# Weight folds in three bunches, loads reordered, and fewer unread products in a two-layer attention and expert kernel

## What was changed

The folds come in three bunches: all heads behind the first adjacency, all output pairs behind the second, all W_qr pairs behind the third. x is loaded in four batches from ScalarE's queue, ctx is the first load of SP's, and the large loads wait for the last batch of x. Up is loaded in two parts, six experts when the output folds are done and two when the W_qr transposes are; the rope tables go ahead of gate; the wait for down moves to its first use. The context transposes go batch by batch. Of the unread products, 16 become 6 before the last adjacency, 5 come at the start and 10 before the last hidden transposes; the second last tile's down product goes ahead of the last tile's transposes.

```diff
-HEADS_OF = (range(0, 6), range(6, 11), range(11, HEADS), ())
-PAIRS_OF = ((), (0, 1, 2), (3, 4, 5, 6), (7,))
+HEADS_OF = ((), range(HEADS), (), ())
...
         def _(sp):
-            sp.dma_start(w0q_sb[:, :], w0q).then_inc(S["w0_in"], 16)
+            sp.dma_start(ctx_sb, ctx.rearrange("b (h p) d -> p (b h) d", p=P)).then_inc(S["ctx_in"], 16)
             sp.dma_start(w0k_sb[:, :], w0k).then_inc(S["w0_in"], 16)
-            sp.dma_start(ctx_sb, ctx.rearrange("b (h p) d -> p (b h) d", p=P)).then_inc(S["ctx_in"], 16)
-            for h in range(2):
-                sp.dma_start(x_sb[:, 4 * h:4 * h + 4, :], x_v[:, 4 * h:4 * h + 4, :]).then_inc(S[f"x_in{h}"], 16)
...
+            sp.wait_ge(S[f"x_in{B - 1}"], 16)
             sp.dma_start(w1q_sb, w1q.rearrange("(h k) m -> k h m", k=HK)).then_inc(S["w1q_in"], 16)
             sp.dma_start(kcq_sb, kcq.rearrange("h k q -> k h q")).then_inc(S["kcq_in"], 16)
...
+            sp.wait_ge(S["a_ok"], HEADS)
+            sp.dma_start(gate_sb, gate_w.rearrange("e (c p) i -> p e c i", p=P)).then_inc(S["gate_in"], 16)
+            for name, e in (("m_ok", slice(0, 6)), ("wrT_ps", slice(6, E))):
+                sp.wait_ge(S[name], PAIRS)
+                sp.dma_start(up_sb[:, e], up_w[e].rearrange("e (c p) i -> p e c i", p=P)).then_inc(S["up_in"], 16)
...
         def _(act):
...
+            for b in range(B):
+                act.dma_start(x_sb[:, 2 * b:2 * b + 2, :], x_v[:, 2 * b:2 * b + 2, :]).then_inc(S[f"x_in{b}"], 16)
+                if b == 0:
+                    act.dma_start(w0q_sb[:, :], w0q).then_inc(S["w0_in"], 16)
...
         # ScalarE and VectorE before the first slot
-            act.wait_ge(S["up_in"], 16)
-            act.wait_ge(S["down_in"], 32)
+            act.wait_ge(S["up_in"], 32)
...
         def _(dve):
...
-            for t in range(T):
-                if t % 4 == 0:
-                    dve.wait_ge(S[f"x_in{t // 4}"], 16)
-                moments(t, "stat_ok")
+            for b in range(B - 1):
+                moments_in(b)
...
             for b in range(B):
                 top_k(b)
+                if b == 0:
+                    moments_in(B - 1)
...
         def _(pe):
...
+            pe.wait_ge(S["ident_ok"], 1)
+            for _ in range(5):
+                pe.matmul(ps[7][:, 0:P], ident[:, :], ident[:, :], start=True, stop=True)
...
+                if b == 2:
+                    pe.wait_ge(S["wo_in"], 16)
+                    pe.wait_ge(S["kckv_in"], 16)
+                    out_weights_T(0)
+                    for a in range(PAIRS):
+                        if a + 1 < PAIRS:
+                            out_weights_T(a + 1)
+                        out_weights(a)
+                if b == 3:
+                    pe.wait_ge(S["wkr_in"], 32)
+                    pe.wait_ge(S["wqr_in"], 16 * 12)
+                    fold_T(0)
+                    for a in range(PAIRS):
+                        if a + 1 < PAIRS:
+                            fold_T(a + 1)
+                        fold_weights(a)
                 if 0 < b < B - 1:
                     router(b - 1)
                 if b == B - 1:
-                    keep_running(16)
+                    keep_running(6)
                 adjacency_T(b)
...
-            pe.wait_ge(S["up_in"], 16)
-            pe.wait_ge(S["down_in"], 32)
+            pe.wait_ge(S["up_in"], 32)
...
                 if s:
                     pe.wait_ge(S["ys_ok"], s)
+                else:
+                    pe.wait_ge(S["down_in"], 32)
...
             down2(T - 3)
+
+            pe.wait_ge(S["silu2_ok"], T)
+            for _ in range(10):
+                pe.matmul(ps[0][:, 0:P], identb[:, :], identb[:, :], start=True, stop=True)
             hidden_T2(T - 2)
+            down2(T - 2)
             hidden_T2(T - 1)
-            down2(T - 2)
             down2(T - 1)
```

More of the change, by code:

```diff
@@ L189, in program @@
         psb = [ps[i].bitcast(BF16) for i in range(8)]
-        names = """x_in0 x_in1 ctx_in w0_in gam_in router_in rope_k_in wkr_in w1q_in kcq_in wo_in kckv_in
+        names = """x_in0 x_in1 x_in2 x_in3 ctx_in w0_in gam_in router_in rope_k_in wkr_in w1q_in kcq_in wo_in kckv_in
             gate_in up_in down_in zero_out ident_ok masks_ok kvr_ok ctxT_ps ctxT_ok g_ps g_ok uT_ps uT_ok
@@ L248, in _ @@
         def _(sp):
-            sp.dma_start(w0q_sb[:, :], w0q).then_inc(S["w0_in"], 16)
+            sp.dma_start(ctx_sb, ctx.rearrange("b (h p) d -> p (b h) d", p=P)).then_inc(S["ctx_in"], 16)
             sp.dma_start(w0k_sb[:, :], w0k).then_inc(S["w0_in"], 16)
-            sp.dma_start(ctx_sb, ctx.rearrange("b (h p) d -> p (b h) d", p=P)).then_inc(S["ctx_in"], 16)
-            for h in range(2):
-                sp.dma_start(x_sb[:, 4 * h:4 * h + 4, :], x_v[:, 4 * h:4 * h + 4, :]).then_inc(S[f"x_in{h}"], 16)
             sp.dma_start(krope[:, :, :, :], rope_k.rearrange("k (t p) j -> p k t j", p=P)).then_inc(S["rope_k_in"], 16)
             sp.dma_start(gam[:, 0:1], gamma.to_broadcast([P, 1])).then_inc(S["gam_in"], 16)
+            sp.wait_ge(S[f"x_in{B - 1}"], 16)
             sp.dma_start(w1q_sb, w1q.rearrange("(h k) m -> k h m", k=HK)).then_inc(S["w1q_in"], 16)
             sp.dma_start(kcq_sb, kcq.rearrange("h k q -> k h q")).then_inc(S["kcq_in"], 16)
+            sp.dma_start(router_sb[:, :, :], router.rearrange("(c p) e -> p c e", p=P)).then_inc(S["router_in"], 16)
+            sp.dma_start(wo_sb, wo.rearrange("(c p) n -> p c n", p=P)).then_inc(S["wo_in"], 16)
+            sp.dma_start(kckv_sb, kckv.rearrange("h k d -> k h d")).then_inc(S["kckv_in"], 16)
             sp.wait_ge(S["wkr_zero"], 1)
@@ L262, in _ @@
                              wkr.rearrange("(a g) c r -> g c a r", g=2)[g]).then_inc(S["wkr_in"], 16)
-            sp.dma_start(wo_sb, wo.rearrange("(c p) n -> p c n", p=P)).then_inc(S["wo_in"], 16)
-            sp.dma_start(kckv_sb, kckv.rearrange("h k d -> k h d")).then_inc(S["kckv_in"], 16)
-            sp.dma_start(router_sb[:, :, :], router.rearrange("(c p) e -> p c e", p=P)).then_inc(S["router_in"], 16)
             wqr_v = wqr.rearrange("(a g) q r -> g q a r", g=2)
@@ L277, in _ @@
                          zero[:, :].unsqueeze(1).to_broadcast([P, SLOTS, D])).then_inc(S["zero_out"], 16)
[L279 to L287, removed]
             rope_v = rope_q.rearrange("k p (j n) -> p k j n", j=3)
@@ L295, in _ @@
                 sp.dma_start(rope_sb[row:row + count, :, chunk, :], rope_v[at:at + count, :, j, :]).then_inc(S["rope_q_in"], 16)
+            sp.wait_ge(S["a_ok"], HEADS)
[3 more added lines that the diff above has]
+                sp.dma_start(up_sb[:, e], up_w[e].rearrange("e (c p) i -> p e c i", p=P)).then_inc(S["up_in"], 16)
+            for h, (name, count) in enumerate((("adj_ok", T), ("logit_ps", B))):
+                sp.wait_ge(S[name], count)
+                e = slice(h * E // 2, (h + 1) * E // 2)
+                sp.dma_start(down_sb[:, e], down_w[e].rearrange("e (c p) i -> p e c i", p=P)).then_inc(S["down_in"], 16)
             sp.wait_ge(S["scat_mid"], 16)
@@ L329, in _ @@
             n = [0]
-            pool.memset(lnT[:, 1, :], 0.0).then_inc(S["wkr_zero"], 1)
             for m, dt in ((ident, 0), (identb, 0)):
@@ L335, in _ @@
                                    pattern=[[-1, P]], channel_multiplier=1).then_inc(S["ident_ok"], 1)
+            pool.memset(lnT[:, 1, :], 0.0).then_inc(S["wkr_zero"], 1)
             pool.memset(neghalf[:, :], -0.5)
@@ L449, in context_T @@
                 act.copy(ctxT[:, b * N:(b + 1) * N], ps[CTXT_BANK[b]][0:DC, 0:N]).then_inc(S["ctxT_ok"], 1)
+            for b in range(B):
+                act.dma_start(x_sb[:, 2 * b:2 * b + 2, :], x_v[:, 2 * b:2 * b + 2, :]).then_inc(S[f"x_in{b}"], 16)
+                if b == 0:
+                    act.dma_start(w0q_sb[:, :], w0q).then_inc(S["w0_in"], 16)
+            context_T(0)
             act.wait_ge(S["g_ps"], 1)
             act.copy(g_sb[:, :], ps[2][0:DC, 0:DC]).then_inc(S["g_ok"], 1)
-            context_T(0)
-            context_T(1)
             for b in range(B):
@@ L457, in _ @@
                 act.mul(uT[:, b * N:(b + 1) * N], ps[UT_BANK[b]][0:DC, 0:N], 1.0 / 16.0).then_inc(S["uT_ok"], 1)
-                if b == 0:
-                    context_T(2)
-                    context_T(3)
+                if b + 1 < B:
+                    context_T(b + 1)
                 for t in (2 * b, 2 * b + 1):
@@ L497, in _ @@
                            .then_inc(S["a_ok"], 1)
[L498 to L509, removed]
+                if b == 2:
+                    for a in range(PAIRS + 1):
+                        if a < PAIRS:
+                            act.wait_ge(S["woT_ps"], a + 1)
+                            act.copy(woT_sb[:, a % 2], ps[5 + a % 2][:, :].rearrange("p (h m) -> p h m", h=2)).then_inc(S["woT_ok"], 1)
+                        if a:
+                            act.wait_ge(S["m_ps"], a)
+                            act.copy(m_all[:, a - 1, :], ps[7][:, 0:D]).then_inc(S["m_ok"], 1)
```

(34 more changed lines are left out.)

## The computation

```python
# layer 1: adjacency from the context, top 76 of 256 kept in each row
sim = einsum('bhnd,bhmd->bnm', Q(ctx), K(ctx)) / (8 * 4)
A = sigmoid(sim) * (sim >= kth_largest(sim, 76))
A = (A + A.T) * 0.5
x = x + (1 - gamma) * layernorm(x) + gamma * A
# layer 2: each token through one of 8 experts (256 -> 512 -> 256)
h = layernorm(x);  route = sigmoid(h @ router_w)
e = argmax(route)
x = x + max(route) * ((silu(h @ gate_w[e]) * (h @ up_w[e])) @ down_w[e])
# layer 3: 16 heads, scores by rope(q) W_qr . rope(ctx) W_kr
q_big = rope(einsum(layernorm(x) @ Wq.T, w_kc_q))
scores = (q_big @ W_qr) @ (kv_r @ W_kr).T
x = x + (softmax(scores) @ kv_r @ w_kc_kv.T) @ Wo.T
# layer 4: gated FFN with rounded weights and activations (256 -> 1024 -> 256)
x = x + qlinear(silu(qlinear(h, w_gate)) * qlinear(h, w_up), w_down)
```

## Where the time went without the edit

| what | value |
|---|---|
| time, median of 3 runs | 472.69 us (472.38 to 473.42) |
| the profiled execution: its time, its span | 472.38 us, 470.5 us |
| granted TensorE clock, mean share of full speed | 0.967 |
| busy: PE, DVE, ACT, POOL | 412.7, 353.8, 273.7, 157.4 us |
| chain that ended last: PE, DVE, ACT, DMA | 75%, 10%, 6%, 5% |
| gate, up (4 MB each), to landing | 15.8, 15.5 us |
| down (two halves of 2 MB), median to landing | 17.6 us |
| scatter to moe_in, median to landing | 5.7 us |
| gather from moe_out, median to landing | 2.8 us |

### Its profile

One profiled execution on the slowest core, in us unless ns is written; L12 is line 12 of the kernel. 1 busy time (PEld: TensorE's weight loads), 2 busy tenths in 40 slices (PEclk: granted clock), 3 DMA queues, 4 the chain that ended last, 5 costly groups with the idle time before them and its releaser, 6 DMA issues.

```text
span 470.5 us, 9222 instructions
## 1 busy us (share of the span) xinstructions
PE 412.7 (88%) x3196; PEld 291.3 (62%) x3196; DVE 353.8 (75%) x858; ACT 273.7 (58%) x683; POOL 157.4 (33%) x282
## 2 busy tenths in 40 slices
PE   5779888228999989999999999999999989789974
PEld 2467767125566653666677777767777757566743
DVE  2999997405777753799888788889888865558775
ACT  3456542113777751056966677677666674557882
POOL 3996563240000005555444334444443330110100
PEclk9999989758999999999999999999999989999998
DMA  7984185991011101630000000000000000000001
GB/s 203 315 228 142 50 308 195 367 309 47 24 47 47 35 24 56 194 120 1 1 1 3 1 0 1 2 1 1 1 2 1 1 1 2 1 0 2 22 31 38
DMA packets 32653, 33.27 MB, mean 71 GB/s; under 512 B 10592, under 2 KB 27488, under 8 KB 32352
## 3 DMA queue, kind: packets, MB, share of 16 engines
q1 hardware_dynamic: 31840, 30.59, 20.5%
q0 software_dynamic: 768, 2.10, 1.4%
HBM read 27.96 MB, written 4.72 MB: 69 GB/s over the span
## 4 chain that ended last, share of the span: by engine, by line
PE 75%; DVE 10%; ACT 6%; DMA 5%; issue 2%; POOL 1%; SPq 0%; ACTq 0%; DVEq 0%; POOLq 0%
PE psum L1342 17%; PE psum L1273 8%; PE psum L1354 6%; PE psum L1418 6%; PE psum L1365 6%; PE psum L1394 6%; PE psum L1380 4%; DMA big<-in_L_ffn_down_w_dram 4%; PE psum L1275 3%; PE psum L1123 3%; PE psum L1488 2%; PE psum L1109 2%; DVE big L953 2%; PE psum L1499 1%; PE psum L1310 1%
## 5 line engine op out<-in xcount | busy, mean ns | idle before, releaser
L1342 PE MATMUL psum<-lnT,a_all 128*128 128x256 f32 x384 | 91.1, 387 | 1.0 <-ACT lnT L608 0.7
L1342 PEld LDWEIGHTS psum<-lnT,a_all 128*128 128x128 f32 x384 | 70.4, 190 | 21.1 <-issue 11.1
L953 DVE TENSOR_TENSOR big<-psum,rope_sb 128x768 f32<-128x768 f32 x64 | 58.2, 951 | 24.4 <-PE psum L1342 24.4
L417 POOL TENSOR_TENSOR big<-big 64x512 f32<-64x512 f32 x31 | 39.2, 1265 | 104.7 <-DVE big L953 104.7
L625 ACT ACTIVATE ln_sb<-psum,nmax 128x256 f32<-128x256 f32 x128 | 60.3, 483 | 17.9 <-DVE nmax L961 17.9
L970 DVE TENSOR_SCALAR ln_sb<-ln_sb,rsum 128x256 f32<-128x256 f32 x128 | 64.0, 560 | 1.1
L637 ACT COPY big<-psum 128x512 f32<-128x512 f32 x64 | 34.4, 589 | 42.8 <-PE psum L1380 42.8
L961 DVE TENSOR_REDUCE nmax<-psum 128x2 f32<-128x512 f32 x64 | 41.0, 682 | 7.3 <-PE psum L1365 7.3
L418 POOL TENSOR_TENSOR big<-big 64x512 f32<-64x512 f32 x31 | 39.9, 1288 | 1.8
L547 ACT COPY ln<-big 128x1024 f32 x21 | 21.9, 1047 | 27.4 <-DMA big<-in_L_ffn_down_w_dram 16.4
L1273 PE MATMUL psum<-wst,lnT 128*32 128x512 f32 x120 | 36.1, 593 | 0.6 <-DVE wst L863 0.2
(11 more groups left out here) (215 smaller groups left out, 913.7 us busy)
## 6 DMA issues: line engine op xcount, KB each, us to landing
big<-in_L_ffn_gate_w_dram SPq DMA_DIRECT2D x1, 4096.0 KB, 15.8
big<-in_L_ffn_up_w_dram SPq DMA_DIRECT2D x1, 4096.0 KB, 15.5
big<-in_L_ffn_down_w_dram SPq DMA_DIRECT2D x2, 2048.0 KB, 17.6
big<-in_L_xattn_Wq_dram SPq DMA_DIRECT2D x1, 2048.0 KB, 11.9
big<-in_L_xattn_Wo_dram SPq DMA_DIRECT2D x1, 2048.0 KB, 11.3
big<-in_L_xattn_w_kc_q_dram SPq DMA_DIRECT2D x1, 1536.0 KB, 16.7
moe_in<-zero SPq DMA_DIRECT2D x1, 1280.0 KB, 6.3
ln_sb<-moe_in SPq DMA_DIRECT2D x10, 128.0 KB, 2.2
```

What stands on the lines that cost most here:

```text
L953: ins = dve.tensor_tensor(prod[:, s % 2, at, :], q, rope_sb[:, k], ALU.mult)
L1342: mm = pe.matmul(ps[bank + j // 2][:, (j % 2) * N:(j % 2 + 1) * N], a_all[:, p, c, at:at + P], lnT[:, c, b * N:(b + 1) * N], start=(c == 0 ...
```

## Measured

Faster: a run takes 1.6% less time than it did.

| what | before | after |
|---|---|---|
| time, median of 4 runs each | 472.53 us (471.47 to 473.42) | 465.37 us (463.21 to 466.86) |
| ratio, 95% interval | | 0.9842 (0.9802 to 0.9882) |
| the profiled execution: its time, its span | 472.38, 470.5 us | 466.86, 464.9 us |
| granted TensorE clock, mean | 0.967 | 0.971 |
| last scatter transfer issued to first tokens transposed | 9.00 us | 4.54 us |

The kernel is 7.2 us faster by these medians.

The account below looks back on a forecast made before the run. The prediction took VectorE up to the last adjacency, then the scatter and TensorE's wait for down, to set the pace. 2.5 + 3.5 + 0.7 - 0.6 = 6.1 us, from 472.69 to 466.6 us, range 464.0 to 469.6 us.

Parts of the forecast that it names:

- Down awaited at its first use, and the queue empty at the scatter: Expert entry after the router: token loads leave near 103.3 us, tokens transposed near 106 instead of 109.52 us; gain 3.5 us.
- x first: Start of the first stage: x ahead of the large loads starts VectorE's top-k earlier, one moments batch moving behind; net 2.5 us.
- The start at 9.5 us: VectorE's first top-k in the first stage: claimed to start at about 9.5 us instead of 13.03 us.
- The end: Last two tiles' down products, 2.80 us behind the last transposes: half runs earlier, VectorE's copy fills some room; gain 0.7 us.
- An idler TensorE at a lower clock: Before the last adjacency: a TensorE idling more may run it and the router at a lower clock; minus 0.6 us.
- the prediction's way to a slower kernel: Heads and folds ahead of adjacencies: if late, VectorE stalls some 8 us, time 474.5 us; chance of slower 0.05.

## Looking back

### Why the prediction was right in its sum and wrong in several of its terms

**The main cause.** The time fell from 472.53 to 465.37 us, and the largest single part of that, about half, comes from the loads: the expert weights and the rope tables are out of the way when the tokens are scattered. Six of the eight experts' up weights are now loaded in the middle of the first stage, so down lands earlier, and the rope tables come before gate. TensorE's unread products, which stand ahead of the tokens, wait for the fifth of the eight scatter transfers. That transfer took 6.2 us to land in the kernel before and 2.4 us in the changed one, so these products begin earlier, and the first tokens follow on them at once. From the issue of the last transfer to the first transposed tokens the kernel before needs 9.0 us, and the changed one 4.5 to 5.3 us. With those loads alone put back, the fifth transfer took 6.2 us again, this stretch was 8.93 us and the time 2.8 us longer than with the new loads in the same series (468.54 us, against 465.78 us for the changed kernel with nothing but the wait for down put back).

**Down awaited at its first use, and the queue empty at the scatter: 3.5 us.** The size was right (2.8 us in time, 3.7 to 4.5 us in the traces). But the two halves of that step are not partners. The wait's place shows no gain: with the wait put back the changed kernel took 465.78 us, and moved alone in the kernel before it gave 470.95 against 471.9 us, ratio 0.9987 (0.9959 to 1.0014), with the first tokens 8.97 us behind the last scatter issue instead of 9.00 us. The chain before named the down weights as the last thing that ended TensorE's wait, and they landed at 103.06 us; but the fifth scatter transfer had begun at 96.73 us and took 6.2 us, so it landed less than 0.2 us before them. Only the load order did the work. And the path was only in part the forecast's. It worked the time out from the landing of the last transfer and of the token loads behind it; but in every profile the tokens were there 0.2 to 2.4 us before the unread products ended, so that the fifth transfer and these products set the time. Whether fewer unread products there would save time was not tried. The Trainium skill, "DMA: Bandwidth & Descriptors", section "Issuing engines are not separate DMA queues", says that transfers issued by different engines run interleaved on the same 16 DMA engines. The traces agree: a scatter transfer issued by GpSimd lands in 2.4 us (median) without SyncE's large loads beside it and in 5.7 us with them.

**x first: a net 2.5 us.** This term was mis-sized. With the first loads of before put into the changed kernel, the last x was begun at 77.79 us instead of 77.41 us: 0.4 us, which is within what executions with the new loads differ by (77.41 to 78.16 us at the same clock). Two things were missed. The start at 9.5 us was too early, since the top-k also needs the similarities, and VectorE waited for ScalarE's copy of them until 10.40 us. And the 13.03 us of the profile before were no property of its load order: moments began at 8.78 us there, and at 7.61 and 7.45 us in two other profiles with the same first loads, so that the top-k started at 11.86 and 11.70 us. Of an apparent 2.6 us, 1.3 us were the landing in that one execution and 1.06 us the batch of moments that only moved.

**The end: 0.7 us.** This term was mis-sized too: 1.4 us in the trace, from 4.38 to 2.93 us. I took the 2.80 us of the last two tiles' down products, two groups of eight, as their price, but they ran at a granted clock of 0.64; at 1.00 one group takes 1.06 us. What the order of the products gives is about 0.3 us by estimate, less than forecast. The rest is the clock, for which the forecast had no term: with the old end the last transposes run at 0.50 and take 1.03 us, with the new one at 1.00 and 0.60 us, and the products behind them gain likewise.

**An idler TensorE at a lower clock: minus 0.6 us.** With bunched folds this cost did not appear. VectorE waited 2.12 us for the last adjacency before the change and 2.12 us in four of the five profiles with bunched folds; in these four the granted clock was 1.00 from 45 to 82 us and the last x was begun between 77.41 and 78.16 us, against 79.53 us before. But it was seen in one profile: with the folds interleaved as before and only 6 unread products, TensorE idled 2.84 us ahead of the last adjacency, ran it at 0.50, and VectorE waited 3.54 us. In the fifth profile, the changed kernel's own, the clock was 0.89 and 0.83 between 45 and 70 us, the folds ended at 77.0 us, behind VectorE's last adjacency operation (75.3 us), and the last x came at 80.13 us. That is the prediction's way to a slower kernel in small, in which the folds ahead of the last adjacency are late and VectorE stalls: bunching does leave TensorE without room when its clock falls. It cost 2.7 us there, not 8 us, in an execution 1.5 us above the median; the other three were not profiled.

**What adds up.** Two profiles show where the time went: that of the kernel before (472.38 us), and that of the changed kernel with only the wait for down put back (465.83 us, clock 1.00 from 45 to 82 us). The last x is 2.0 us earlier, the stretch from there to the first tokens 3.7 us shorter (26.31 us, against 29.99 us), and the end 1.4 us shorter: 7.1 us, for 6.6 us in the two times. The medians differ by 7.2 us in the first comparison and by 6.1 us (465.78 against 471.9) in the later one. So the sum of 6.1 us came out, but in part by luck: of the 2.0 us of the first stage the first loads explain at most 0.4 us. The forecast's 2.5 us for them was too much, and what it lacked, a faster first stage from elsewhere and a faster end, made up for it. The rest of the first stage stays open. All three profiles with interleaved folds show a clock below 1.00 between 45 and 82 us, and four of five with bunched folds show 1.00. That bunching keeps the clock up is likely by this, but not shown: putting the folds back cost 3.0 us, but brought the late up load with it and left the unread products ahead of the last adjacency at 6. The unread products at the start and the context transposes batch by batch were not put back alone.

### What to carry to other kernels

A wait for a large load that ends last in the chain need not be what holds the work: ask what else it waits for, and whether the load delays that too. Here the scatter was in flight beside the load and landed less than 0.2 us before it, so moving the wait gave nothing that could be measured and moving the loads gave 2.8 us. Before a row's length enters a sum, look at the clock it ran at: the two product groups at the end took 2.80 us at 0.64, and one takes 1.06 us at 1.00. Before a start time of one profile enters a sum, see whether it repeats in another execution of the same loads.

### What the runs showed of the hardware that was not expected

The first x load of the old order was read for the first time at 8.78, 7.61 and 7.45 us in three profiles, with the same loads ahead of it. And a granted clock that a view prints need not rest on a record: in the changed kernel's profile the clock records begin at 32.8 us, and what lies before counts as 1.00. The first two products of its first adjacency took 1.22 us at 26.74 us, in such a stretch. Two products of the same form, first in an adjacency and after a wait as well, took 1.22 us in the run with the folds interleaved as before, at 77.36 us, where the records show 0.50 (1.2 GHz), and 0.70 us in the run with the end as before, at 75.34 us, where they show 1.00 (2.4 GHz). By these lengths the products at 26.74 us ran at the lower level, although the view says 1.00; that is an estimate, not a record.
